# A five-layer graph network with the adjacency as the moving operand instead of the loaded weights

## The chip, the cores and the metric

The kernel runs on one core of a Trainium2 chip. A core has TensorE (PE in the profile; its weight loads are PEld), VectorE (DVE), ScalarE (ACT), GpSimd (POOL), and SyncE (SP), which here issues the DMAs. The metric is the time of one execution in device microseconds (us), the median of several runs. All times below come from those runs or from one profiled execution.

## What is computed

There are N = 3125 nodes with 256 features and 50000 edges, sorted by destination. The reference, cut to what matters:

```python
# stage 0: weighted sum over edges, times W0, residual, layernorm
h  = segment_sum(edge_weight[:, None] * x[src], dst, N)
x1 = layernorm(x + h @ W0.T + b0)
# stage 1: five layers, x0 = x1
out = x1
for _ in range(5):
    agg = segment_sum(out[src], dst, N)
    agg = agg / maximum(deg, 1.0)[:, None]        # deg: edges into each node
    out = relu((0.1 * x1 + 0.9 * agg) @ W1)
result = layernorm(x1 + out)
```

## The kernel before

Nodes lie in NB = 25 blocks of 128. The kernel first builds the dense adjacency of counts, `adj`, in fp16: for destination block d and source block b a 128 x 128 tile with sources on the partitions. In the same **build stage** it makes the weighted adjacency and the sums of stage 0. This takes the first 901 us, in loops over windows of 16 destinations, and ends when DVE has added the last products to `h` (`add_pair`, L710).

The **transition** follows. DVE makes mean and deviation of 5 blocks of `h` at a time (`layernorm_group`), POOL normalizes them (L380), and PE turns each block (`turn_item`, two fp32 transposes) and multiplies it by W1 (`multiply_item`, six products). fp16 alone is too coarse, so every fp32 operand is split into a high and a low fp16 part: ACT copies the high part, DVE subtracts it to get the low part. A product of two such pairs is three matmuls (high x high, high x low, low x high) for each of KC = 2 halves of the features, so six.

The **five layers** use (A x) W = A (x W): what lies in `z` is x W1 of each block, 256 high and 256 low columns. `layer_block` makes one destination block: for each of the 25 source blocks it loads the tile `adj[:, d, b, :]` as weights and moves the 256 high columns, then loads it again and moves 257 columns (the low ones and a column of ones, which sums to the degree). That is 50 matmuls (L975) accumulated in one PSUM bank. After source block 10 of each destination block PE turns the block made before it, and after source block 18 multiplies that by W1, for the next layer. DVE takes the degree's reciprocal (L788, L791), scales the sum and adds 0.1 x1 W1, which SP loads from memory block by block (`base_ring`); ACT applies the relu (L565). The last layer makes no items; DVE adds x1, and layernorms in groups of G = 5 blocks end the kernel. Each engine's instructions run in the order in which they are written, with semaphores between engines; loops are hardware loops (`Fori`).

The core of a layer is this:

```python
for half in range(2):
    width = D + half
    last = nc.tensor.matmul(ps[:, AGG + j, 0:width], adj[:, it * G + j, b, :],
                            z[:, (1 - parity) * NB + b, half * D:half * D + width], ...)
```

## Time and profile before

| | us |
|---|---|
| median of 3 runs | 1759.55 |
| lowest and highest | 1756.76, 1764.29 |
| profiled execution, its own time | 1762.26 |
| its span, first to last instruction | 1760.5 |
| PE busy in the span | 1555.5 (88%) |
| DVE, ACT, POOL busy | 923.0, 804.4, 199.2 |

The span falls in four stages: the build to 901 us, the transition to 959.6, the layers' matmuls to 1747.5, and 13.0 us of tail. The durations that the profile gives to single matmuls include their latency; since they overlap, the distance from one start to the next is the cost of one in a stream.

### The profile page before, as it was taken

Reading aid. Unit: us, or ns where it says so; the run is one execution under the profiler, and the core shown is the slowest. Engines: PE = TensorE matmul, PEld = TensorE weight load, DVE = VectorE, ACT = ScalarE, POOL = GpSimd, SP = SyncE. Lnnn points to the kernel's source line nnn. Section 1 sums busy time; section 2 is a strip of 40 time slices with the busy share of each in tenths; the row PEclk is TensorE's granted clock in tenths of the full one; section 3 lists DMA queues with packets and bytes.
Section 4 is the critical chain, followed back from the end, with each engine's and each line's share of the span. In section 5 each row is a group of like instructions: output and inputs, shape, how many; then the busy total and the mean of one; then the engine's idle time right before and its main releaser. Section 6 shows DMA issues by size and latency. Waiting matters only on the chain.

```text
span 1760.5 us, 46492 instructions
## 1 busy us (share of the span) xinstructions
PE 1555.5 (88%) x13011; PEld 1203.9 (68%) x13012; DVE 923.0 (52%) x3136; ACT 804.4 (46%) x2168; POOL 199.2 (11%) x736
## 2 busy tenths in 40 slices
PE   0677889989888988888866999999999999999997
PEld 0423456656565665666445888888888888888886
DVE  3556789878788887887664222222222222222433
ACT  0357779878788887887654111111111111111000
POOL 1422222222111111111033000000000000000000
PEclk9999999999999999999788999999999999999999
DMA  2000000000000000000013000000000000002002
GB/s 95 1 1 1 1 2 0 1 1 0 1 1 1 1 1 1 1 1 1 1 52 119 22 21 21 19 21 21 21 21 19 19 21 21 21 18 99 22 25 77
DMA packets 29895, 34.85 MB, mean 20 GB/s; under 512 B 2648, under 2 KB 28741, under 8 KB 29672
## 3 DMA queue, kind: packets, MB, share of 16 engines
q1 hardware_dynamic: 29800, 33.88, 5.9%
q14 instruction: 72, 0.59, 0.1%
q8 instruction: 23, 0.38, 0.1%
HBM read 24.12 MB, written 9.75 MB: 19 GB/s over the span
## 4 chain that ended last, share of the span: by engine, by line
PE 77%; DVE 8%; issue 6%; ACT 3%; DVEq 2%; DMA 1%; POOLq 1%; SPq 1%; POOL 0%; ACTq 0%
PE ps L975 40%; PE ps L910 10%; PE ps L400 6%; PE ps L884 5%; PE ps L887 5%; PE ps L890 5%; PE ps L900 4%; PE ps L389 2%; DVE lo_rows L696 1%; DVEq L247 1%; DVE h L710 1%; DMA wgt_raw<-in_edge_weight 1%; DVE key_rows L698 1%; ACT lo_rows L462 1%; ACT wadj L474 1%
## 5 line engine op out<-in xcount | busy, mean ns | idle before, releaser
L975 PE MATMUL ps<-z,adj 128*128 128x256 f16 x6250 | 731.3, 273 | 3.4 <-DVE z L800 2.1
L975 PEld LDWEIGHTS ps<-z,adj 128*128 (+1 forms) x6250 | 609.6, 98 | 90.0 <-issue 4.8
L462 ACT ACTIVATE lo_rows<-lo_rows,scal 128x128 f16<-128x128 f16 x666 | 239.8, 400 | 81.1 <-DVE lo_rows L696 81.0
L884 PE MATMUL ps<-key_rows,lo_rows 128*128 128x400 f16 x666 | 235.0, 353 | 27.3 <-DVE key_rows L698 24.9
L910 PE MATMUL ps<-y,wadjT 128*128 (+1 forms) x1875 | 242.8, 277 | 4.3 <-ACT wadjT L486 2.3
L887 PE MATMUL ps<-key_rows,lo_rows 128*128 128x400 f16 x666 | 235.7, 354 | 2.6 <-ACT lo_rows L462 2.0
L890 PE MATMUL ps<-key_rows,lo_rows 128*128 128x400 f16 x666 | 235.9, 354 | 1.9 <-DVE lo_rows L702 1.0
L696 DVE TENSOR_SCALAR lo_rows<-iota_lo,scal 128x128 f16<-128x128 f16 x666 | 165.7, 249 | 109.7 <-issue 55.5
L910 PEld LDWEIGHTS ps<-y,wadjT 128*128 128x128 f16 x1875 | 182.1, 99 | 53.8 <-ACT wadjT L486 8.9
L363 POOL TENSOR_TENSOR scal<-tab,win_key 128x4 f32 (+1 forms) x666 | 144.9, 219 | 651.2 <-ACT lo_rows L462 273.6
L710 DVE TENSOR_TENSOR h<-ps,h 128x512 f32<-128x512 f32 (+1 forms) x325 | 203.6, 661 | 16.1 <-PE ps L910 15.8
L698 DVE TENSOR_SCALAR key_rows<-iota_key,scal 128x400 f16<-128x400 f16 x666 | 210.9, 317 | 0.5 <-issue 0.5
L427 DVE TENSOR_TENSOR z<-ps,z 128x256 f32 (+1 forms) x126 | 53.5, 425 | 258.5 <-ACT z L423 258.0
L486 ACT ACTIVATE wadjT<-ps 128x512 f16<-128x512 f16 (+1 forms) x325 | 172.2, 576 | 16.5 <-PE ps L900 16.3
L417 DVE TENSOR_TENSOR outT<-ps,outT 128x256 f16<-128x256 f32 x151 | 63.6, 421 | 199.3 <-ACT outT L410 199.3
L900 PE MATMUL ps<-identh,wadj 128*128 128x128 f16 x1250 | 103.3, 222 | 54.5 <-issue 51.8
L423 ACT ACTIVATE z<-ps 128x256 f32 (+1 forms) x126 | 48.2, 383 | 218.4 <-PE ps L400 218.4
L684 DVE TENSOR_TENSOR wadj<-ps,wadj 128x400 f16<-128x400 f32 x200 | 114.1, 570 | 59.0 <-ACT wadj L474 56.2
L565 ACT ACTIVATE outb<-pre 128x256 f32<-128x256 f32 x100 | 41.6, 416 | 210.3 <-DVE pre L794 210.3
L474 ACT ACTIVATE wadj<-ps 128x400 f16<-128x400 f32 x200 | 100.2, 501 | 74.5 <-PE ps L890 67.5
L900 PEld LDWEIGHTS ps<-identh,wadj 128*128 128x128 f16 x1250 | 85.8, 99 | 68.5 <-issue 63.9
L465 ACT ACTIVATE lo_rows<-lo_rows,scal 128x128 f16<-128x128 f16 x333 | 131.0, 393 | 0.0
(117 smaller groups left out, 1111.0 us busy)
## 6 DMA issues: line engine op xcount, KB each, us to landing
base_ring<-base_scratch SPq DMA_DIRECT2D x125, 128.0 KB, 2.0
x_scratch<-h SPq DMA_DIRECT2D x5, 640.0 KB, 2.9
base_scratch<-base_ring SPq DMA_DIRECT2D x25, 128.0 KB, 1.7
h<-x_scratch SPq DMA_DIRECT2D x1, 3200.0 KB, 11.3
h<-in_x SPq DMA_DIRECT2D x1, 3072.0 KB
result<-h SPq DMA_DIRECT2D x4, 640.0 KB
result<-h SPq DMA_DIRECT2D x1, 512.0 KB
w<-in_L_gnn_W SPq DMA_DIRECT2D x1, 256.0 KB, 10.7
```

Of the source, the lines that this page charges most:

```text
L363: nc.gpsimd.tensor_tensor(out=scal[:, s, q, :], in0=tab[:, chunk + q, :], in1=win_key[:, w, :], op=ALU.subtract).then_inc(scal_ready[s][q], 1)
L462: nc.scalar.activation(rows[:, q, 1, :], rows[:, q, 0, :], ACT.Copy, scale=scal[:, s, q, 2:3]).then_inc(wh_made[s][q], 1)
L486: nc.scalar.activation(wadjT[:, q % 2, 0:n], trh[q % 2][:, 0:n], ACT.Copy).then_inc(wadjT_copied, 1)
L696: nc.vector.tensor_scalar(rows[:, q, 0, :], iota_lo[:], scal[:, s, q, 1:2], None, ALU.is_equal).then_inc(lo_made[s][q], 1)
L698: nc.vector.tensor_scalar(key_rows[s][:, q], iota_key[:], scal[:, s, q, 0:1], None, ALU.is_equal).then_inc(key_made[s][q], 1)
L710: nc.vector.tensor_tensor(out=h[:, 2 * q:2 * q + n, :], in0=ps[:, L0B + q % 2, 0:n * D].rearrange("p (b c) -> p b c", c=D), in1=h[:, 2 * q ...
L884: nc.tensor.matmul(ps[:, CNT + side, 0:NB * WIN], lo_rows[s][:, q, 0, :], keys, start=False, stop=True, skip_group_check=True)
L887: nc.tensor.matmul(ps[:, WGT + side, 0:NB * WIN], lo_rows[s][:, q, 1, :], keys, start=False, stop=True, skip_group_check=True)
L890: nc.tensor.matmul(ps[:, WGT + side, 0:NB * WIN], lo_rows[s][:, q, 2, :], keys, start=False, stop=True, skip_group_check=True).then_inc(ro ...
L900: last = nc.tensor.transpose(trh[q % 2][:, b % 2, half, :], wadj[slot][:, half, b, :], identh[:])
L910: last = nc.tensor.matmul(to, wadjT[:, q % 2, b % 2, a, :], y[:, y_at(d) + c, :], start=(n == 0), stop=(n == 2))
L975: last = nc.tensor.matmul(ps[:, AGG + j, 0:width], adj[:, it * G + j, b, :], z[:, (1 - parity) * NB + b, half * D:half * D + width], start ...
```

## The change

The operands of the layers' matmuls change places. The weights loaded are now a half of the features of a source block (`xs`, 128 sources x 128 features, high or low part), and what moves is the adjacency, for GW = 448 destinations at a time. For this `adj` is stored in halves of 64 destinations, 50 of them, and a group of GH = 7 halves is read as 7 runs of 64 elements. NG = 7 groups cover the nodes. The result is the mean's numerator, features on the partitions, destinations along the row; so it is not turned before it is multiplied by W1.

- The order of the two products is changed too: x is aggregated, then multiplied by W1. For each group and each half of the features DVE multiplies by `inv` (0.9 / degree, the same on each partition) and adds 0.1 x1 transposed (`x0T`); ACT and DVE split the result into `hT`; PE multiplies by W1 (`make_blocks`) after 8 source blocks of the next group. ACT and DVE take the relu out of PSUM and split it into `xs` in the same steps.
- `inv` comes from 175 further matmuls ahead of the layers, with ones as weights and all of `adj` moving; DVE turns each group's sums into factors (`mean_factors`), SP stores one row of each, and loads it, spread over the partitions, for each group of each layer.
- `x0T` comes from 50 transposes in layer 0's first group, which ACT scales and SP stores; SP loads 448 columns of it for each group.
- The normalization after stage 0 is on DVE instead of POOL, and the blocks aren't turned or multiplied by W1 there: they are split into `xs` directly.
- All loops over layers and groups are written out instead of `Fori`.

The diff, cut to its core:

```diff
...
-    adj, adj_end = place("adj", (P, NB, NB, P), F16)
+    HALF = P // 2
+    adj, adj_end = place("adj", (P, 2 * NB, NB, HALF), F16)
...
-    ZW = 2 * D + 2
-    z, z_end = place("z", (P, 2 * NB, ZW), F16)
...
+    xs, _ = place("xs", (P, 2, NB, 2, D), F16)
+    h_start = z_start + NB * 2 * D * 2
...
+    GH = 7
+    GW = GH * HALF
+    NG = -(-N // GW)
...
+    hT, o = place("hT", (P, KC, 2, 2 * GW), F16, shared)
+    XR = 5
+    x0T_ring, _ = place("x0T_ring", (P, XR, KC, P), F32, shared)
...
+    x0T, o = place("x0T", (P, KC, GW), F32, o)
+    mean, o = place("mean", (P, GW), F32, o)
...
+    inv, o = place("inv", (P, GW), F32, o)
...
+    ones16_layers, o = place("ones16_layers", (P, P), F16, o)
...
+    x0T_dram = nc.dram_tensor("x0T_scratch", [P, KC, NB * P], F32).ap()
+    inv_dram = nc.dram_tensor("inv_scratch", [NG, GW], F32).ap()
...
-    TB, TB_LAYERS = (5, 4), (5, 5)
+    TB = (5, 4)
+    ZL, X0B, DEGB = 4, (5, 6), (2, 3, 4, 7, 2, 3, 4)
...
+    INV_AFTER = {1: (0, 1), 2: (2, 3), 3: (4, 5), 4: (6,)}
+
+    def group_blocks(g):
+
+        done, known = min(NB, (g + 1) * GW // P) if g < NG - 1 else NB, g * GW // P
+        return [(b, b * P - g // 2 * 2 * GW) for b in range(known, done)]
...
+            for b in range(NB):
+                store_x0T(b)
...
+            for layer in range(LAYERS):
+                for g in range(NG):
+                    if layer + g > 0:
+                        sp.wait_ge(mean_lo, 2 * (layer * NG + g))
+                    sp.dma_start(x0T[:], x0T_dram[:, :, g * GW:(g + 1) * GW]).then_inc(x0T_loaded, 16)
+                    sp.dma_start(inv[:], inv_dram[g:g + 1, :].broadcast_to([P, GW])).then_inc(inv_loaded, 16)
+                if layer == LAYERS - 2:
+                    sp.wait_ge(agg_done, 2 * NG * (LAYERS - 1))
+                    sp.dma_start(h[:], x1_dram).then_inc(x1_loaded, 16)
...
-            for g in range(NB // G):
-                pool.wait_ge(rstd_made, g + 1)
-                for i in range(g * G, (g + 1) * G):
-                    nc.gpsimd.tensor_scalar(h[:, i, :], h[:, i, :], mean_var[:, i, 0:1], rstd[:, i:i + 1],
-                                            ALU.subtract, ALU.mult).then_inc(x1_ready, 1)
...
-                nc.scalar.activation(adj[:, d, :, bass.ds(column, WIN)],
+                nc.scalar.activation(adj[:, d * 2 + column // HALF, :, bass.ds(column % HALF, WIN)],
...
+            act.wait_ge(w1_split, 1)
+            for b in range(NB):
+                act.wait_ge(x0_turned, b + 1)
+                if b >= XR:
+                    act.wait_ge(x0_stored[b % XR], 16 * (b // XR))
+                nc.scalar.activation(x0T_ring[:, b % XR], ps[:, X0B[b % 2], 0:D].rearrange("p (k c) -> p k c", k=KC),
+                                     ACT.Copy, scale=ALPHA).then_inc(x0_copied, 1)
...
+            for layer in range(LAYERS):
+                for g in range(NG):
+                    n = layer * NG + g
+                    at_ = g % 2 * GW
+                    if n >= 2:
+
+                        act.wait_ge(out_done, hT_free(layer, g))
+                    for k in range(KC):
+                        act.wait_ge(meant, 2 * n + k + 1)
+                        nc.scalar.activation(hT[:, k, 0, at_:at_ + GW], x0T[:, k, :], ACT.Copy).then_inc(mean_hi, 1)
+                    if layer < LAYERS - 1:
+                        for b, _ in group_blocks(g):
+                            act.wait_ge(out_done, layer * NB + b + 1)
+                            nc.scalar.activation(xs[:, (layer + 1) % 2, b, 0, :], ps[:, ZL + b % 4, 0:D],
+                                                 ACT.Relu).then_inc(x_hi, 1)
+                    else:
+                        deviation(NB // G + g + 1, len(group_blocks(g)))
...
+                for b in blocks:
+                    last = nc.vector.tensor_scalar(h[:, b, :], h[:, b, :], mean_var[:, b, 0:1], rstd[:, b:b + 1],
+                                                   ALU.subtract, ALU.mult)
+                return last
...
+            def x1_lo(n):
+                for b in range(n * G, (n + 1) * G):
+                    dve.wait_ge(x_hi, b + 1)
+                    nc.vector.tensor_tensor(out=xs[:, 0, b, 1, :], in0=h[:, b, :], in1=xs[:, 0, b, 0, :],
+                                            op=ALU.subtract).then_inc(x_lo, 1)
+
+            def mean_factors(g):
+
+                to = (mean, inv)[g % 2]
+                dve.wait_ge(deg_summed, g + 1)
+                if g >= 2:
+                    dve.wait_ge(inv_stored[g % 2], 16 * (g // 2))
+                link(nc.vector.tensor_scalar(to[:], ps[:, DEGB[g], 0:GW], 1.0, 1 / (1 - ALPHA), ALU.max, ALU.mult))
+                nc.vector.reciprocal(to[:], to[:]).then_inc(inv_made, 1)
...
+            nc.vector.memset(ones16_layers[:], 1.0).then_inc(ones_made, 1)
...
-            layernorm_group(0, 1).then_inc(rstd_made, 1)
-
-            dve.wait_ge(w1_copied, 1)
-            nc.vector.tensor_tensor(out=w1s[:, :, 1, :], in0=w1, in1=w1s[:, :, 0, :], op=ALU.subtract).then_inc(w1_split, 1)
...
-            for i in range(NB + 1):
-                if i % G == 0 and i // G + 1 < NB // G:
-                    layernorm_group(i // G + 1, i // G + 2).then_inc(rstd_made, 1)
-                if i < NB:
-                    split_item_lo(NB + i, i % G)
-                if i > 0:
-                    keep_item_lo(NB + i - 1, (i - 1) % G, z[:, i - 1, :])
...
+            for n in range(NB // G):
+                layernorm(range(n * G, (n + 1) * G), n + 1).then_inc(x1_ready, 1)
+                if n > 0:
+                    x1_lo(n - 1)
+                else:
+                    dve.wait_ge(w1_copied, 1)
+                    nc.vector.tensor_tensor(out=w1s[:, :, 1, :], in0=w1, in1=w1s[:, :, 0, :],
+                                            op=ALU.subtract).then_inc(w1_split, 1)
+                for g in INV_AFTER.get(n, ()):
+                    mean_factors(g)
+            x1_lo(NB // G - 1)
...
+            for layer in range(LAYERS):
+                for g in range(NG):
+                    n = layer * NG + g
+                    at_ = g % 2 * GW
+                    dve.wait_ge(x0T_loaded, 16 * (n + 1))
+                    dve.wait_ge(inv_loaded, 16 * (n + 1))
+                    for k in range(KC):
+                        dve.wait_ge(agg_done, 2 * n + k + 1)
+                        if k > 0:
+                            dve.wait_ge(meant, 2 * n + k)
+                        link(nc.vector.tensor_tensor(out=mean[:], in0=ps[:, AGG + n % 2 * 2 + k, 0:GW], in1=inv[:],
+                                                     op=ALU.mult))
+                        nc.vector.tensor_tensor(out=x0T[:, k, :], in0=x0T[:, k, :], in1=mean[:],
+                                                op=ALU.add).then_inc(meant, 1)
+                    if n >= 2:
+                        dve.wait_ge(out_done, hT_free(layer, g))
+                    for k in range(KC):
+                        dve.wait_ge(mean_hi, 2 * n + k + 1)
+                        nc.vector.tensor_tensor(out=hT[:, k, 1, at_:at_ + GW], in0=x0T[:, k, :],
+                                                in1=hT[:, k, 0, at_:at_ + GW], op=ALU.subtract).then_inc(mean_lo, 1)
+                    blocks = [b for b, _ in group_blocks(g)]
+                    if layer < LAYERS - 1:
+                        for b in blocks:
+                            dve.wait_ge(x_hi, (layer + 1) * NB + b + 1)
+                            nc.vector.scalar_tensor_tensor(
+                                out=xs[:, (layer + 1) % 2, b, 1, :], in0=ps[:, ZL + b % 4, 0:D], scalar=0.0,
+                                in1=xs[:, (layer + 1) % 2, b, 0, :], op0=ALU.max, op1=ALU.subtract).then_inc(x_lo, 1)
...
-            pe.wait_ge(l0_added, count(l0_added, NB * NPAIR))
-            pe.wait_ge(w1_split, 1)
-            for i in range(NB + 1):
-                if i < NB:
-                    pe.wait_ge(x1_ready, count(x1_ready, i + 1))
-                    turn_item(NB + i, i % G, h[:, i, :])
-                if i > 0:
-                    multiply_item(NB + i - 1, (i - 1) % G, w1s)
...
-            def layer_block(layer, parity, it, j, item_too):
...
+            pe.wait_ge(ones_made, 1)
+            pe.wait_ge(wadjT_copied, count(wadjT_copied, NB * NPAIR))
+            for g in range(NG):
+                if g >= 4:
+                    pe.wait_ge(inv_made, g - 3)
                 for b in range(NB):
-                    if b == 10 and item_too:
-                        pe.wait_ge(relu_done, count(relu_done, g + 1))
-                        turn_item(item, j, outb, TB_LAYERS)
-                    if b == 18 and item_too:
-                        multiply_item(item, j, w1s)
-                    if b == NB - 1:
-                        pe.wait_ge(z_lo, count(z_lo, (layer + 2) * NB + 1))
-                    for half in range(2):
-
-                        width = D + half
-                        last = nc.tensor.matmul(ps[:, AGG + j, 0:width], adj[:, it * G + j, b, :],
-                                                z[:, (1 - parity) * NB + b, half * D:half * D + width],
-                                                start=(b == 0 and half == 0), stop=(b == NB - 1 and half == 1),
-                                                skip_group_check=True)
-                last.then_inc(agg_done, 1)
...
+                    last = nc.tensor.matmul(ps[:, DEGB[g], 0:GW], ones16_layers[:], adj[:, g * GH:(g + 1) * GH, b, :],
+                                            start=(b == 0), stop=(b == NB - 1))
+                last.then_inc(deg_summed, 1)
...
+            def make_blocks(layer, g):
+                for b, at_ in group_blocks(g):
+                    if layer < LAYERS - 1 or b < 4:
+                        pe.wait_ge(x_lo, (layer + 1) * NB + max(b - 3, 0))
...
+                    n = 0
+                    for k in range(KC):
+                        for a, c in ((0, 0), (0, 1), (1, 0)):
+                            last = nc.tensor.matmul(ps[:, ZL + b % 4, 0:D], hT[:, k, a, at_:at_ + P], w1s[:, k, c, :],
+                                                    start=(n == 0), stop=(n == 3 * KC - 1))
+                            n += 1
+                    last.then_inc(out_done, 1)
...
+            for layer in range(LAYERS):
+                for g in range(NG):
+                    n = layer * NG + g
...
+                    for b in range(NB):
+                        if b == 8 and n > 0:
+                            pe.wait_ge(mean_lo, 2 * n)
+                            if n == 1:
+                                pe.wait_ge(x0_copied, NB)
+                                pe.wait_ge(inv_made, NG)
+                            make_blocks(*divmod(n - 1, NG))
...
+                        for k in range(KC):
+                            for c in range(2):
+                                last = nc.tensor.matmul(ps[:, AGG + n % 2 * 2 + k, 0:GW], xs[:, layer % 2, b, c, k * P:(k + 1) * P],
+                                                        adj[:, g * GH:(g + 1) * GH, b, :],
+                                                        start=(b == 0 and c == 0), stop=(b == NB - 1 and c == 1),
+                                                        skip_group_check=True)
+                            if b == NB - 1:
+                                last.then_inc(agg_done, 1)
+                        if n == 0:
+                            if b >= 2:
+                                pe.wait_ge(x0_copied, b - 1)
+                            for k in range(KC):
+                                last = nc.tensor.transpose(ps[:, X0B[b % 2], k * P:(k + 1) * P],
+                                                           h[:, b, k * P:(k + 1) * P], identf[:])
+                            last.then_inc(x0_turned, 1)
+            pe.wait_ge(mean_lo, 2 * NG * LAYERS)
+            make_blocks(LAYERS - 1, NG - 1)
```

How it moves instructions, in three places. **First place, PE behind the build stage.** Before, from the last product of stage 0, with `h` the normalized blocks and `outT` their turned halves:

```order
L910 MATMUL ps<-y,wadjT 128x256 x3
L945 REGISTER_ALU
L945 COMPARE_AND_BRANCH
L389 MATMUL ps<-identf,h 128x128 x4
L400 MATMUL ps<-w1s,outT 128x256 x6
L389 MATMUL ps<-identf,h 128x128 x2
```

and now, with the sums of the degrees, then the start of layer 0's first group:

```order
L931 MATMUL ps<-y,wadjT 128x256 x3
L966 REGISTER_ALU
L966 COMPARE_AND_BRANCH
L976 MATMUL ps<-adj,ones_layers 128x448 x175
L1012 MATMUL ps<-adj,xs 128x448 x4
L1022 MATMUL ps<-identf,h 128x128 x2
```

The products with W1 are gone from here, and 175 matmuls of 448 columns stand ahead of the first layer.

**Second place, PE inside a layer.** Before, around the turning of a block (the rows without a tile are register work):

```order
L975 MATMUL ps<-z,adj 128x256
L975 MATMUL ps<-z,adj 128x257
L966 REGISTER_ALU
L387 ISA
L389 MATMUL ps<-identf,outb 128x128 x2
L975 ISA
L975 MATMUL ps<-z,adj 128x256
L975 MATMUL ps<-z,adj 128x257
L975 ISA
```

and now, from 8 source blocks of layer 0's second group on:

```order
L1012 MATMUL ps<-adj,xs 128x448 x32
L989 MATMUL ps<-w1s,hT 128x256 x18
L1012 MATMUL ps<-adj,xs 128x448 x100
L989 MATMUL ps<-w1s,hT 128x256 x24
L1012 MATMUL ps<-adj,xs 128x448 x100
```

Pairs of 256 and 257 columns have become rows of 448, 100 to a group, with 3 or 4 blocks' products with W1 between them, and nothing is turned there.

**Third place, DVE behind the build stage**, at the end of the second layernorm group (stage 1's input). Before:

```order
L757 TENSOR_TENSOR ln<-ln 128x5
L758 TENSOR_TENSOR ln<-ln 128x5
L759 TENSOR_SCALAR ln<-ln 128x5
L760 TENSOR_TENSOR rstd<-ln 128x5
L417 TENSOR_TENSOR outT<-ps,outT 128x256 x2
L427 TENSOR_TENSOR z<-ps,z 128x256
```

and now:

```order
L772 TENSOR_SCALAR h<-h,mean_var,rstd 128x256 x5
L779 TENSOR_TENSOR xs<-h,xs 128x256 x5
L788 TENSOR_SCALAR mean<-ps 128x448
L789 RECIPROCAL mean<-mean 128x448
L788 TENSOR_SCALAR inv<-ps 128x448
L789 RECIPROCAL inv<-inv 128x448
L756 BN_STATS stat<-h 128x6 x5
L759 BN_AGGR mean_var<-stat 128x2 x5
L761 TENSOR_SCALAR ln<-mean_var 128x5
L765 RECIPROCAL ln<-ln 128x5
```

DVE no longer works for PE's items between two layernorm groups; it normalizes, splits and makes factors of 448 columns.

## Rows read from the trace of the kernel before

**Rows 1.** The page: busy tenths and clock in 40 slices, the chain by line.

```profile
PE   0677889989888988888866999999999999999997
...
PEclk9999999999999999999788999999999999999999
...
PE ps L975 40%; PE ps L910 10%; PE ps L400 6%; PE ps L884 5%; PE ps L887 5%; PE ps L890 5%; PE ps L900 4%; PE ps L389 2%; DVE lo_rows L696 1%; DVEq L247 1%; DVE h L710 1%; DMA wgt_raw<-in_edge_weight 1%; DVE key_rows L698 1%; ACT lo_rows L462 1%; ACT wadj L474 1%
```

**Rows 2.** Windows: us, busy us (count) per engine, PEclk, DMA share, GB/s.

```profile
911.00:930.00 19.00, 12.95 (x77) 9.93 (x75) 11.31 (x41) 8.22 (x27) 12.56 (x11) 0.78 0.35 131
...
959.00:964.00 5.00, 4.36 (x25) 3.33 (x26) 0.00 (x0) 0.00 (x0) 0.00 (x0) 0.66 0.34 100
...
1000.00:1700.00 700.00, 698.72 (x6289) 614.79 (x6288) 190.38 (x602) 113.03 (x288) 0.00 (x0) 1.00 0.08 26
...
1747.50:1760.50 13.00, 0.00 (x0) 0.00 (x0) 6.14 (x25) 0.21 (x1) 0.00 (x0) 0.67 0.13 45
```

**Rows 3.** Timeline of PE over one destination block: start us, us, engine, line.

```profile
983.05 0.38 PE L389 MATMUL ps<-identf,outb 128*128 128x128 f32 x2
983.26 1.94 PE L975 MATMUL ps<-z,adj 128*128 128x256 f16 x16
985.04 0.82 PE L400 MATMUL ps<-w1s,outT 128*128 128x256 f16 x6
985.70 3.95 PE L975 MATMUL ps<-z,adj 128*128 128x256 f16 x34
989.48 0.38 PE L389 MATMUL ps<-identf,outb 128*128 128x128 f32 x2
```

**Rows 4.** Timeline of PE, 400-column products in the build stage.

```profile
402.04 0.33 PE L884 MATMUL ps<-key_rows,lo_rows 128*128 128x400 f16 x1
...
403.56 0.60 PE L910 MATMUL ps<-y,wadjT 128*128 x4
```

**Rows 5.** Timeline after the build stage: the last add, first layernorm group.

```profile
900.30 1.02 DVE L710 TENSOR_TENSOR h<-ps,h 128x512 f32<-128x512 f32 x2 [0.17 <-PE ps L910]
...
901.35 1.73 DVE L747 BATCH_NORM_STATS2 stat<-h 128x6 f32<-128x256 f32 x5
...
904.86 0.17 DVE L760 TENSOR_TENSOR rstd<-ln 128x5 f32<-128x5 f32 x1
904.94 0.68 DVE L767 TENSOR_TENSOR w1s<-base_ring,w1s 128x512 f16<-128x512 f32 x1
```

**Rows 6.** Groups of DVE by form: busy us, mean ns of one, idle.

```profile
L791 DVE RECIPROCAL scale<-scale 128x1 f32<-128x1 f32 x125 | 20.5, 164 | 4.6 <-DVE scale L788 0.2
...
L638 DVE TENSOR_TENSOR cand<-active,chunk_no 128x392 f32<-128x392 f32 x4 | 2.3, 567 | 0.1
...
L755 DVE RECIPROCAL ln<-ln 128x5 f32<-128x5 f32 x10 | 1.9, 189 | 2.7 <-ACT ln L528 2.7
L759 DVE TENSOR_SCALAR ln<-ln 128x5 f32<-128x5 f32 x10 | 1.8, 184 | 0.3
...
L634 DVE TENSOR_SCALAR active<-ps,win_no 128x392 f32<-128x392 f32 x2 | 1.3, 626 | 0.1
```

**Rows 7.** Groups of ACT by form.

```profile
L524 ACT ACTIVATE w1s<-base_ring 128x512 f16<-128x512 f32 x1 | 0.6, 621 | 0.0
```

**Rows 8.** Timeline of PE at the start of the layers.

```profile
959.64 4.03 PE L975 MATMUL ps<-z,adj 128*128 128x256 f16 x20 [2.08 <-DVE z L800]
963.46 0.43 PE L389 MATMUL ps<-identf,outb 128*128 128x128 f32 x2
```

**Rows 9.** The page: DMA issues, KB each, median us to landing.

```profile
base_ring<-base_scratch SPq DMA_DIRECT2D x125, 128.0 KB, 2.0
x_scratch<-h SPq DMA_DIRECT2D x5, 640.0 KB, 2.9
base_scratch<-base_ring SPq DMA_DIRECT2D x25, 128.0 KB, 1.7
h<-x_scratch SPq DMA_DIRECT2D x1, 3200.0 KB, 11.3
```

**Rows 10.** Timeline of the end.

```profile
1748.97 1.73 DVE L747 BATCH_NORM_STATS2 stat<-h 128x6 f32<-128x256 f32 x5
...
1752.68 1.70 DVE L822 TENSOR_SCALAR h<-h,mean_var,rstd 128x256 f32<-128x256 f32 x5
...
1754.84 0.36 SPq L308 DMA_DIRECT2D result<-h  x1
```

263 lines of the change are left out of this document (98 added, 165 removed).

## The prediction

> **What bounds the kernel now.** I read the 40 slices first, then the chain, then windows. In the slices [rows 1] PE stands at 6 to 9 tenths through the build, falls to 6 around slices 20 and 21, and stays at 9 from there to the end at full clock. The chain that ended last gives 40% of the span to L975, the layers' adjacency products. From 1000 to 1700 us PE is busy 698.7 of 700.0 us at granted clock 1.00, DVE 190 and ACT 113 [rows 2]: the layers are bound by PE alone. One destination block repeats every 6.43 us (983.05 to 989.48) [rows 3]: two transposes 0.21, 16 + 34 adjacency matmuls in 1.78 + 3.78 us, which is 111.2 ns each, and six products with W1 in 0.66 us, 110 ns each. A column costs 1/2.4 ns at that clock, so 256.5 of them cost 106.9 and 4.3 ns are fixed. Weight loads are beside this work (614.8 us busy in the 700) and not on top of it.
>
> The transition is another thing. The last add ends at 901.3 [rows 5] and the layers' first matmul starts at 959.64 [rows 8]. There PE is busy about two thirds, at clock 0.78 from 911 to 930 [rows 2], and the engines pass each block around.
>
> **The layers after the change.** Before: 5 x 25 x 50 = 6250 matmuls of 256.5 columns. Now: 5 x 7 x 100 = 3500 of 448. Columns are nearly the same, 1.60 against 1.57 million. The nearest row for a long matmul is the build stage's 400 columns: nine from 402.04 to 403.56 [rows 4] are 168.9 ns each, 166.7 of columns and 2.2 fixed. So 448 cost 186.7 + 2.2 = **189 ns**; with the 4.3 fixed of the 256-column rows it is 191, the other end. I take 189, as 400 is nearer to 448. A group of 100 takes 18.9 us, a layer 132.3 against 139.0 before.
>
> The products with W1 stay six per block, 0.66 us. The turning goes: 101 x 0.21 = 21 us off PE in the layers, 50 transposes (5 us) come back in layer 0.
>
> What could put waits into this? After a group ends, DVE makes two multiplies and two adds of 448 columns. L638, 392 columns, is 567 ns [rows 6]; at one column per 0.96 GHz cycle (the ratio of L638 to its length, roughly 1.04 ns) 448 cost 0.63, four 2.6 us with gaps. 0.4 of it begins before the group's end, since the first half is ready two matmuls earlier. Then ACT's copy (L524, 512 columns, 621 ns [rows 7]; 448 about 0.57) and DVE's subtraction 0.65: in all **3.8 us**. PE waits for it only at its ninth source block, 32 x 0.189 = 6.05 us after the group's end. 2.3 us of cover are left, so I cost this at nothing. Without the cover each us costs 34 us over the groups. Queued behind this on DVE and ACT are only the splits of the 3 or 4 blocks just made, about 3 us of a group of 21. SP loads 448 KB of `x0T` and 224 KB of `inv` behind each group; 640 KB land in 2.9 us [rows 9], against 17 us that are free. The 3200 KB for the last layernorm take 11.3 us ahead of such a load; 3.8 + 11.3 + 3 is 18, still under 21.5.
>
> **The transition after the change.** Nothing up to 901.3 moves. From 901.4:
>
> - PE sums degrees: 100 matmuls, 18.9 us, then 75 more, each 25 of which wait for a factor from DVE; the last 25 wait for the third factor, at about 933, and end at about 937. All this lies beside DVE's work.
> - DVE, the layernorm of 5 blocks: statistics to `rstd` 901.35 to 905.03, 3.7 us [rows 5]; now also its five normalizations, 1.70 as L822 shows [rows 10], as POOL's part comes to it: 5.45 with its gaps. Five of these: 27.2.
> - DVE, the W1 split 0.7 [rows 5], and `x1_lo`, 5 subtractions like L822's 1.70, three times before the last layernorm ends: 5.1.
> - DVE, the factors: a scale out of PSUM (L634, 392 columns, 626 ns; 448: 0.68, 0.7 with its gap) and a **reciprocal of 448 columns**. No row shows it. The rows of reciprocals are 1 column, 164 ns, and 5 columns, 189 [rows 6]: 6.25 ns per further column. Straight on, 448 cost 2.96 us. The low end is one column per cycle like L638, 0.63 us. The scalar operation L759, also 5 columns, is 184 in the mean, little less than the reciprocal's 189, and this speaks for the low end; but 1 and 5 columns of the same operation are the nearest rows, and I follow their slope, 2.95. Six factors before the last layernorm ends: 6 x 3.65 = 21.9.
>
> The Trainium skill ("VectorE: DVE Perf Modes", First, the fixed hardware budget) says that the reciprocal is an iterative divide with a repeat count of 8; read as 8 cycles a column at the 0.96 GHz that the skill gives for VectorE ("Trainium Kernel Development and Optimization", NeuronCore Architecture), that is an estimate of 3.7 us, and the sum would be 5 us higher. No row here is long enough to show it.
>
> So the fifth layernorm ends at 901.4 + 27.2 + 0.7 + 5.1 + 21.9 = **956.3**. PE has done source blocks 0 to 2 of layer 0's first group and then waits: its transposes need ACT's copies (`x0_copied`), and ACT comes to these only behind its 25 high parts. The last five of them take about 1.8 us (0.35 each, scaled from L524), a copy 0.4: PE goes on at 958.6. Then 22 source blocks of 4 x 0.189 + 0.21 = 0.97 us: 21.3 and 0.2 for the pair of transposes that stood. PE idled and starts at half clock, as at 959.64, where 20 matmuls took 3.82 us [rows 8], 191 each against 111: 1.6 us lost, 1.8 with the longer matmuls. The group ends at 981.9. `x0T_ring` has 5 slots of 0.97 us, a store of 128 KB lands in 1.7 to 2.0 us [rows 9]: no wait.
>
> Then one stall: the last transpose's copy (0.4), its store (2.0), the first load of `x0T` and `inv` (3.0 to 3.6 with the issues), then DVE's and ACT's 3.8, about 10 us against a cover of 6.05: 4 us, and 1 for the clock. I take **5**, between 0 and 8.
>
> **The sum.** 981.9 + 34 groups x 18.9 (642.6) + 121 blocks x 0.66 (79.9) + 5 = 1709.4, where the last group's matmuls end. The tail before was 13.0 [rows 2]. Now it is 3.8 to `hT`, four blocks of products 2.6 (4.9 at half clock; I take 3.5), 0.6 for the last residual, a layernorm of four 3.3 and 1.4 of normalizing, and 6.1 from the last normalization (1754.38) to the end of the span [rows 2, 10]: 18.7. The span ends at 1728.1, 32.4 under 1760.5. The profiled execution's own 1762.26 becomes 1729.9; the median of the runs shown is 2.7 lower, and gives **1727**.
>
> Where the 32 us come from: the adjacency matmuls give 34, the turning 16 net. Against that, 20 more blocks are multiplied by W1 behind the transition (126 products of blocks less the 25 that stood ahead of the layers, against 121 now) at 13, the stall costs 5 and the tail 6. The transition gives 3 (PE goes on at 958.6 with 3 source blocks done, against 959.6 with none), and 3 us are waits that the layers of before had: 787.9 us between 959.6 and 1747.5 against 785 of their products.
>
> **The rivals.**
>
> A. As above, 1727, alone within 1712 to 1743: 191 ns for 189 adds 7, a worse stall 3, the tail at half clock 2, a dearer reciprocal 5. Chance 0.52.
>
> B. The reciprocal runs at a column per cycle: 6 x 2.32 = 14 less. 1713. For it speaks that every other DVE row scales so; against it the two reciprocal rows. 0.13.
>
> C. The moving adjacency is no longer one run of columns but 7 of 64, 3200 bytes apart, and no moving operand of before was cut so: all rows of PE are contiguous. If each run costs what a matmul's start costs, 2.2 ns, then 6 more starts are 13 ns on each of 3575 matmuls and on the 175: +48, **1775, slower**. It decides from 1.5 ns per further run (32.4 us / 3675 / 6). Against it: ACT writes `adj` in runs of 16 elements, and DVE and ACT show no price for that. 0.12.
>
> D. The chain from sums to `hT` outlasts 6.05 us, as waits between DVE and ACT add up (four hand-overs of 0.2 each would still fit). At 7.0 us: 34 x 0.95 = 32, 1759, no change. 0.08.
>
> E. The ring of `x0T` is served one block at a time, copy and store in turn: 2.1 us per source block instead of 0.97, +25: 1752. SP's queue also holds the factors' stores ahead of it, which fit now. 0.10.
>
> F. A matmul of 448 columns starts the next after no more than one of 256 does, 111 ns: 3500 x 78 ns less, 1454. The row of 400 columns at 168.9 excludes it nearly. 0.01. The Trainium skill ("TensorE: Matmul & The Clock Gate", Back-to-back issue gap) gives such a sustained 131 ns for 512 columns in a stream of loads and matmuls, and the trace of before does not agree.
>
> The remaining 0.04 lie between A and E.
>
> **How the numbers follow.** The likeliest case is A, 1727. The range is 1708 to 1757: it takes in A, B and E with their unknowns, and leaves out C, F and most of D, just under 0.2. A change of 0.5% (8.8 us) is about what a measurement here can tell. Faster: A, B, F, the rest and parts of D and E, 0.79. Same: the rest of D and E, 0.09. Slower: C, 0.12.
>
> **What would show it.** In the changed kernel's profile: the 448-column matmuls start 189 to 191 ns apart (A) or over 198 (C); the reciprocal of 448 columns has a mean of 2.9 us (A) or 0.65 (B); PE idles from about 940 to 958 and again a few us in the second group; at the ninth source block of later groups it doesn't wait for `mean_lo` (else D); copies of `x0T` about 1 us apart (else E); the tail is 18 to 19 us. The forecast would be most wrong if a wait recurs with each group, as any us there counts 34 times.

## The result, and the profile of the changed kernel

The changed kernel takes a median of **1731.07 us** (1728.80 to 1738.88, four runs); the kernel before, on the same chip, 1758.24 (1756.76 to 1764.29, four runs). The ratio is 0.9843 with a 95% interval of 0.9816 to 0.987. The forecast was 1727, range 1708 to 1757. The profiled execution is the changed kernel's slowest: its own time is 1738.88, its span 1737.1.

The page: the same 40 slices as [rows 1], the chain by line, the group that took L975's place with its weight loads, and the two loads that SP makes for each group:

```profile
PE   0677889989888988889777699999999999999996
...
PEclk9989999999989989899999899999999999999998
...
PE ps L1012 38%; PE ps L931 11%; PE ps L905 5%; PE ps L908 5%; PE ps L911 5%; PE ps L989 5%; PE ps L921 4%; DVE lo_rows L706 1%; DVEq L262 1%; DVE h L720 1%; DMA wgt_raw<-in_edge_weight 1%; DVE key_rows L708 1%; ACT wadj L499 1%; ACT lo_rows L487 1%; PE ps L433 1%
...
L1012 PE MATMUL ps<-adj,xs 128*128 128x448 f16 x3500 | 674.2, 353 | 0.0
L1012 PEld LDWEIGHTS ps<-adj,xs 128*128 128x128 f16 x3500 | 343.3, 98 | 311.3 <-issue 2.0
...
x0T<-x0T_scratch SPq DMA_DIRECT2D x35, 448.0 KB, 3.9
inv<-inv_scratch SPq DMA_DIRECT2D x35, 224.0 KB, 3.8
```

The "mean ns of one" of L1012 is 353, since matmuls overlap in the pipe. What one costs is the distance between starts. Windows show the stages (columns as in [rows 2]):

```profile
911.00:930.00 19.00, 19.00 (x102) 9.79 (x101) 18.21 (x47) 3.50 (x11) 0.00 (x0) 1.00 0.17 70
...
949.00:959.00 10.00, 0.00 (x0) 0.00 (x0) 9.55 (x18) 0.40 (x2) 0.00 (x0) 0.54 0.10 38
...
1000.00:1700.00 700.00, 700.00 (x3985) 390.65 (x3984) 189.06 (x396) 77.64 (x171) 0.00 (x0) 1.00 0.12 38
...
1720.00:1738.00 18.00, 4.19 (x24) 2.97 (x24) 7.51 (x25) 0.79 (x2) 0.00 (x0) 0.63 0.08 25
```

From 1000 to 1700 us PE is busy all the time at full clock, as before. Weight loads fell from 614.8 to 390.7 us of the 700. They lie beside the matmuls in both, so this alone should have bought nothing; e3 below, which makes twice as many, bears this out. In the transition the pattern is another one: DVE is busy 18.2 of 19.0 us, and from 949 to 959 it works alone while PE stands and its granted clock falls to 0.54.

**The transition**, from the timeline of all engines (columns: start us, us, engine, line, operation):

```profile
908.29 1.71 DVE L756 BATCH_NORM_STATS2 stat<-h 128x6 f32<-128x256 f32 x5
...
921.22 0.62 DVE L788 TENSOR_SCALAR mean<-ps 128x448 f32<-128x448 f32 x1
921.88 2.95 DVE L789 RECIPROCAL mean<-mean 128x448 f32<-128x448 f32 x1
...
959.75 1.71 DVE L772 TENSOR_SCALAR h<-h,mean_var,rstd 128x256 f32<-128x256 f32 x5
...
963.46 0.69 PE L1022 MATMUL ps<-identf,h 128*128 128x128 f32 x2 [17.01 <-ACT x0T_ring L566]
```

The first line answers to the 901.35 of [rows 5]: the build stage ends at **908.29**, 6.9 us later, though the change's new code lies behind it. The steps of the transition behind it are near the forecast: the reciprocal 2.95 us, the chain on DVE 908.29 to 961.46, 53.2 us (54.9 forecast), and PE back at work 2.0 us later (2.3 forecast), after 17.01 us of idling.

**The first groups.** PE's timeline. 32 matmuls of the second group, then the first products with W1, which wait for `hT`:

```profile
986.88 6.22 PE L1012 MATMUL ps<-adj,xs 128*128 128x448 f16 x32
998.67 4.02 PE L989 MATMUL ps<-w1s,hT 128*128 128x256 f16 x18 [5.58 <-DVE hT L827]
1002.49 13.83 PE L1012 MATMUL ps<-adj,xs 128*128 128x448 f16 x67
...
1107.23 2.78 PE L989 MATMUL ps<-w1s,hT 128*128 128x256 f16 x24
1109.86 19.08 PE L1012 MATMUL ps<-adj,xs 128*128 128x448 f16 x100
1128.77 2.78 PE L989 MATMUL ps<-w1s,hT 128*128 128x256 f16 x24
```

A later group of four blocks repeats every 21.54 us: 100 adjacency matmuls from 1109.86 to 1128.77, 18.91 us or **189.1 ns each**, and 24 products in 2.63, 109.6 ns each, with no wait between. In the second group PE idles 5.58 us, and 18 products at half clock take 3.82 (998.67 to 1002.49) in place of 1.97, together 7.4 us; the clock stays at half for 2.0 us more, which costs the matmuls behind them another 1.0. Two further profiles of the same layers, e11 and e12, show 6.6 us for the wait and the products, and nothing behind. In e11:

```profile
998.33 3.51 PE L989 MATMUL ps<-w1s,hT 128*128 128x256 f16 x18 [5.20 <-DVE hT L827]
```

This is what ended the wait in the changed kernel, with the load before it:

```profile
989.72 0.58 SPq L336 DMA_DIRECT2D x0T<-x0T_scratch  x1
...
994.67 0.62 DVE L819 TENSOR_TENSOR mean<-ps,inv 128x448 f32<-128x448 f32 x1 [26.41 <-DMA inv<-inv_scratch]
```

**The tail**, which answers to [rows 10]:

```profile
1717.81 0.62 DVE L819 TENSOR_TENSOR mean<-ps,inv 128x448 f32<-128x448 f32 x1 [7.43 <-PE ps L1012]
...
1721.81 4.19 PE L989 MATMUL ps<-w1s,hT 128*128 128x256 f16 x24 [3.76 <-DVE hT L827]
...
1729.80 1.38 DVE L772 TENSOR_SCALAR h<-h,mean_var,rstd 128x256 f32<-128x256 f32 x4
...
1731.62 0.35 SPq L348 DMA_DIRECT2D result<-h  x1
```

From the last group's sums (1717.7) to the span's end are 19.4 us. PE waits 3.76 us for the chain over DVE and ACT to `hT`. Each group has this chain; elsewhere the next group's matmuls cover it, and here nothing does.

### The profile page after: what moved, and what is told of

It is laid out like the page before. It is cut to its first block, busy times and chain, and to the rows that moved or that the text cites. A ratio compares the mean times of both kernels' runs of the same rounds, so it can differ in the third digit from the quotient of the medians.

```text
span 1737.1 us, 35189 instructions
## 1 busy us (share of the span) xinstructions
PE 1528.5 (88%) x10228; PEld 932.1 (54%) x10229; DVE 932.6 (54%) x2894; ACT 760.1 (44%) x2012; POOL 170.6 (10%) x711
## 4 chain that ended last, share of the span: by engine, by line
PE 75%; DVE 9%; issue 7%; ACT 3%; DVEq 2%; DMA 1%; POOLq 1%; SPq 1%; POOL 0%; ACTq 0%
PE ps L1012 38%; PE ps L931 11%; PE ps L905 5%; PE ps L908 5%; PE ps L911 5%; PE ps L989 5%; PE ps L921 4%; DVE lo_rows L706 1%; DVEq L262 1%; DVE h L720 1%; DMA wgt_raw<-in_edge_weight 1%; DVE key_rows L708 1%; ACT wadj L499 1%; ACT lo_rows L487 1%; PE ps L433 1%
## 5 line engine op out<-in xcount | busy, mean ns | idle before, releaser
L1012 PE MATMUL ps<-adj,xs 128*128 128x448 f16 x3500 | 674.2, 353 | 0.0
L1012 PEld LDWEIGHTS ps<-adj,xs 128*128 128x128 f16 x3500 | 343.3, 98 | 311.3 <-issue 2.0
L905 PE MATMUL ps<-key_rows,lo_rows 128*128 128x400 f16 x666 | 235.9, 354 | 30.4 <-DVE key_rows L708 28.0
L819 DVE TENSOR_TENSOR mean<-ps,inv 128x448 f32<-128x448 f32 x70 | 43.7, 625 | 406.6 <-PE ps L1012 376.5
L581 ACT ACTIVATE hT<-x0T 128x448 f16<-128x448 f32 x70 | 40.5, 578 | 484.6 <-DVE x0T L821 484.6
L905 PEld LDWEIGHTS ps<-key_rows,lo_rows 128*128 128x128 f16 x666 | 67.0, 101 | 79.6 <-DVE key_rows L708 48.3
L911 PEld LDWEIGHTS ps<-key_rows,lo_rows 128*128 128x128 f16 x666 | 67.7, 102 | 70.9 <-DVE lo_rows L712 23.3
```

The costliest lines, as they stand in the source:

```text
L905: nc.tensor.matmul(ps[:, CNT + side, 0:NB * WIN], lo_rows[s][:, q, 0, :], keys, start=False, stop=True, skip_group_check=True)
L911: nc.tensor.matmul(ps[:, WGT + side, 0:NB * WIN], lo_rows[s][:, q, 2, :], keys, start=False, stop=True, skip_group_check=True).then_inc(ro ...
L1012: last = nc.tensor.matmul(ps[:, AGG + n % 2 * 2 + k, 0:GW], xs[:, layer % 2, b, c, k * P:(k + 1) * P], adj[:, g * GH:(g + 1) * GH, b, :], ...
```

## The experiments

A mark divides each profile, so that a difference in one stage isn't taken for one in another: the **build end** is the start of the first layernorm's statistics, and the **rest** is the span less that. Ratios are to the kernel before on the same chip.

| kernel | median us | ratio (95%) | span | build end | rest |
|---|---|---|---|---|---|
| before | 1758.24 | | 1760.5 | 901.35 | 859.2 |
| changed | 1731.07 | 0.9843 (0.9816 to 0.987) | 1737.1 | 908.29 | 828.8 |
| e11_changed_again | 1735.18 | 0.9859 (0.9835 to 0.9884) | 1734.0 | 908.29 | 825.7 |
| e12_dve_code_shifted | 1732.68 | 0.9864 (0.9845 to 0.9883) | 1730.5 | 903.68 | 826.8 |
| e1_no_reciprocal | 1712.09 | 0.9702 (0.9679 to 0.9726) | 1713.2 | 903.36 | 809.8 |
| e2_products_after_4 | 1763.46 | 1.0011 (0.9995 to 1.0026) | 1762.7 | 902.86 | 859.8 |
| e3_two_of_224 | 1742.24 | 0.9883 (0.9862 to 0.9904) | 1736.0 | 900.22 | 835.8 |
| e4_contiguous_moving | 1729.90 | 0.9806 (0.9783 to 0.9828) | 1734.9 | 908.12 | 826.8 |
| e5_first_load_early | 1728.22 | 0.9812 (0.9783 to 0.984) | 1722.5 | 902.28 | 820.2 |
| e6_short_reciprocal | 1714.59 | 0.9729 (0.97 to 0.9758) | 1714.5 | 904.61 | 809.9 |
| e7_both | 1702.83 | 0.9667 (0.9642 to 0.9693) | 1703.7 | 902.74 | 801.0 |
| e8_before_split_adj | 1758.29 | 0.998 (0.9962 to 0.9999) | 1758.1 | 899.62 | 858.5 |
| e9_turn_twice | 1780.13 | 1.0122 (1.0091 to 1.0154) | 1779.1 | 898.20 | 880.9 |
| e10_before_258 | 1760.42 | 1.0 (0.9986 to 1.0014) | 1758.5 | 899.50 | 859.0 |

The rest behind the build stage is 828.8, 825.7 and 826.8 in three profiles of the changed layers (the changed kernel, e11, e12), **827.1** in the mean; differences below are to that.

**e1: the reciprocal's cost.** L788 and L789 become one operation:

```diff
-link(nc.vector.tensor_scalar(to[:], ps[:, DEGB[g], 0:GW], 1.0, 1 / (1 - ALPHA), ALU.max, ALU.mult))
-nc.vector.reciprocal(to[:], to[:]).then_inc(inv_made, 1)
+nc.vector.tensor_scalar(to[:], ps[:, DEGB[g], 0:GW], 1.0, 1e-6, ALU.max, ALU.mult).then_inc(inv_made, 1)
```

> The changed kernel with the seven reciprocals of 448 columns left out (the factors are then only scaled sums, so the output isn't the reference's). Theory: the transition is set by DVE's chain, in which six reciprocals of 2.95 us stand ahead of the end of the fifth layernorm, so 6 x 2.95 = 17.7 us go, and the time is 1731 - 17.7 = 1713; PE's sums of degrees (33.1 us without waits) end at 941.5 in the trace's time, just before the fifth layernorm would end (943.7). Rival 1: PE is the bound there as soon as DVE is a little faster, and the gain stops at half, 9 us (1722). Rival 2: the transition hides reciprocals behind something else (the stores of x1, ACT's high parts), 1731.

The timeline of e1:

```profile
903.36 1.71 DVE L756 BATCH_NORM_STATS2 stat<-h 128x6 f32<-128x256 f32 x5
...
937.18 1.71 DVE L772 TENSOR_SCALAR h<-h,mean_var,rstd 128x256 f32<-128x256 f32 x5
...
940.88 0.44 PE L1021 MATMUL ps<-identf,h 128*128 128x128 f32 x2 [1.40 <-ACT x0T_ring L566]
```

From the build end to PE's return are 37.5 us instead of 55.2, and its idle time is 1.40 instead of 17.01. PE returns 17.7 us earlier, as six reciprocals at 2.95 are, so each microsecond of them lay on the path. The rest is 809.8, **17.3 less**, and this is a net: as PE stood only 1.40 us it also came back at full clock, and group 0 took 21.7 us from there (940.88 to 962.61) instead of 23.4 (963.46 to 986.88), 1.7 less; about 2 us are lost again further on, in part at the tail's products, around which this profile has 6.8 us at half clock against 3.4 in the changed kernel's.

**e2: the cover over the chain to `hT`.** The products with W1 come after 4 source blocks of the next group, 16 matmuls or 3.0 us, instead of 8:

```diff
-                        if b == 8 and n > 0:
+                        if b == 4 and n > 0:
```

> The changed kernel with the products with W1 after 4 source blocks of the next group instead of 8. The cover for the chain from the sums to hT falls from 6.05 us to 16 x 0.189 = 3.02. Theory: that chain takes 3.8 to 3.9 us, so each of 34 groups now waits 0.8 to 0.9 us: +27 to +31, 1758 to 1762. Rival (the chain is really near 6 us and the cover only just holds): 3 us in each group, +100, 1831. Other rival: the wait is taken up by matmuls already queued, nothing: 1731.

PE's timeline of e2:

```profile
1104.59 2.79 PE L989 MATMUL ps<-w1s,hT 128*128 128x256 f16 x24 [0.73 <-DVE hT L827]
...
1127.03 2.79 PE L989 MATMUL ps<-w1s,hT 128*128 128x256 f16 x24 [0.73 <-DVE hT L827]
```

A group takes 22.44 us instead of 21.54, 0.90 more. (The 0.73 of the row are counted from the end of the last matmul, which includes its latency.) So in distances between starts, in which the cover is counted too, it is 16 x 0.189 + 0.90 = 3.9 us from a group's end to `hT`; the prediction had 3.8. The second group isn't part of this: there the load sets the wait, as in the changed kernel. 33 groups at 0.90 are 29.7 us. The rest is 32.7 us longer; the 3 us between are as much as the rests of equal kernels differ by. The whole gain is gone: the ratio is 1.0011. An edit of one number, which puts less than a microsecond of waiting into each group, costs what all of the change brings.

**e3: what one more matmul costs.** Each 448-column matmul is cut in two, of 256 and 192 columns, with the same weights loaded again:

```diff
-last = nc.tensor.matmul(ps[:, AGG + n % 2 * 2 + k, 0:GW], xs[:, layer % 2, b, c, k * P:(k + 1) * P],
-                        adj[:, g * GH:(g + 1) * GH, b, :],
+for h0, h1 in ((0, 4), (4, 7)):
+    last = nc.tensor.matmul(ps[:, AGG + n % 2 * 2 + k, h0 * HALF:h1 * HALF],
+                            xs[:, layer % 2, b, c, k * P:(k + 1) * P],
+                            adj[:, g * GH + h0:g * GH + h1, b, :],
...
```

> The changed kernel with each matmul of 448 columns cut into one of 256 and one of 192 with the same weights loaded again (7000 instead of 3500 in the layers). Theory A: a matmul costs its columns and 2.2 ns, so 3500 x 2.2 = +8 us, 1739. Theory B: matmuls of 256 columns or fewer have 4.3 ns fixed, as in the kernel before (111.2 ns for 256.5 columns): 2 x 4.3 - 2.2 = 6.4 ns, +22 us, 1753. Theory C: the weight load of 98 ns sets a floor on each matmul: 192 columns then cost 98 instead of 80, 18 to 20 ns more for each pair, +70 us, 1800. If C holds, halving the weight loads is itself part of the gain.

PE's timeline of e3:

```profile
1102.93 19.33 PE L1013 MATMUL ps<-adj,xs 128*128 128x256 f16 x200
1122.10 2.78 PE L989 MATMUL ps<-w1s,hT 128*128 128x256 f16 x24
```

A group's matmuls take 19.17 us against 18.91: 2.6 ns for each of the 100 further ones, and the rest is 8.7 us longer (2.5 ns x 3500). So the fixed cost of a matmul here is 2.5 ns, near the 2.2 of the 400-column rows, and not the 4.3 of [rows 3]. Twice as many matmuls and loads of weights for the same columns give back about a quarter of the gain behind the build stage.

**e4: seven runs or one (rival C).** The matmuls take 448 columns that lie together, so other entries of the adjacency:

```diff
-                                                        adj[:, g * GH:(g + 1) * GH, b, :],
+                                                        adj[:, g * GH + b // 4, b % 4 * 6:b % 4 * 6 + 7, :],
```

> The changed kernel, but the 448 moving columns of each layer matmul are one contiguous stretch of adj instead of 7 runs of 64 (other entries than the right ones are read, so the output isn't the reference's). Theory: 7 runs of 128 bytes cost nothing, 189 ns apart as now, 1731. Rival C of the prediction: each further run costs something; then this kernel is faster by 3500 x 6 x that price, at 0.2 ns each 4 us (1727), at 1 ns 21 us (1710).

PE's timeline of e4:

```profile
1107.68 19.08 PE L1012 MATMUL ps<-adj,xs 128*128 128x448 f16 x100
1126.60 2.78 PE L989 MATMUL ps<-w1s,hT 128*128 128x256 f16 x24
```

18.92 us for 100 against 18.91, and the rest shorter by 0.3. Six further runs of columns cost nothing that these rows can tell: 0.01 us a hundred. Rival C is out.

**e5: the stall of the second group.** SP loads `x0T` and `inv` of group 0 before it has stored all of x1 transposed:

```diff
+                if b == 14:
+                    for j in range(2):
+                        sp.wait_ge(inv_stored[j], 16 * ((NG + 1 - j) // 2))
+                    for j in range(XR):
+                        sp.wait_ge(x0_stored[j], 16)
+                    sp.dma_start(x0T[:], x0T_dram[:, :, 0:GW]).then_inc(x0T_loaded, 16)
+                    sp.dma_start(inv[:], inv_dram[0:1, :].broadcast_to([P, GW])).then_inc(inv_loaded, 16)
...
```

> The changed kernel; SP loads x0T and inv for the first group after the store of source block 14, not after all 25 stores. Theory: the stall of the second group (PE waits 5.6 us for hT, then runs its 18 products with W1 at half clock, 1.5 to 2 us more) comes from the chain last transpose, copy, store, load; without the load in it, hT is there about when PE wants it, so 5.6 + 1.5 = 7 us go: 1724. Rival: DVE's and ACT's chain behind the last store is long enough to keep half of it: 1728.

PE's timeline of e5:

```profile
980.84 6.22 PE L1017 MATMUL ps<-adj,xs 128*128 128x448 f16 x32
986.89 2.13 PE L994 MATMUL ps<-w1s,hT 128*128 128x256 f16 x18
```

No idle time and full clock: 18 products in 2.13 us. The rest is 820.2, 6.9 less, against the 6.6 to 8.4 read in the three profiles of the changed layers. So the late load made all of the stall, and the half clock went with it. The median alone, 1728.22, would have spoken for the rival's 1728; the kernel before took 1760.83 on this chip against 1758.24, and it is the timeline and the rest that decide.

**e6: the same reciprocal in another shape.** The reciprocal's price goes by columns, and the 3136 sums are alike on each partition. So the scaled sums are stored, loaded as 112 partitions x 28 columns, inverted at once and stored; the layers load them as before:

```diff
-                link(nc.vector.tensor_scalar(to[:], ps[:, DEGB[g], 0:GW], 1.0, 1 / (1 - ALPHA), ALU.max, ALU.mult))
-                nc.vector.reciprocal(to[:], to[:]).then_inc(inv_made, 1)
+                nc.vector.tensor_scalar(to[:], ps[:, DEGB[g], 0:GW], 1.0, 1 / (1 - ALPHA), ALU.max, ALU.mult).then_inc(inv_made, 1)
...
+            dve.wait_ge(small_loaded, 16)
+            nc.vector.reciprocal(small[0:SR], small[0:SR]).then_inc(small_made, 1)
```

> The changed kernel with the same mathematics, but the reciprocals are taken once of 112 x 28 instead of seven times of 448 columns: the scaled sums' rows are stored, loaded as 28 columns on 112 partitions, inverted, stored again, beside the first group's matmuls. Theory: as without reciprocals, 6 x 2.95 = 17.7 us go, 1713; one short reciprocal is 164 + 27 x 6.2 = 0.33 us and hidden. Rival: the further DMAs in SP's queue delay the stores of x0T and so ACT's ring of five and PE: each us there comes back, up to 5 us: 1718.

The DMA view of e6 (KB, us from issue to landing):

```profile
small<-deg_scratch SPq DMA_DIRECT2D x1, 12.2 KB, 1.9
```

And its groups of DVE:

```profile
L816 DVE RECIPROCAL small<-small 112x28 f32<-112x28 f32 x1 | 0.3, 329 | 1.9 <-DMA small<-deg_scratch 1.9
```

One reciprocal of 329 ns does the work of seven of 2.95 us. The rest is 809.9, as short as with no reciprocal at all (809.8).

**e7: both.** e5 and e6 together.

```diff
+                if b == 1:
...
+                    sp.dma_start(small[0:SR], deg_dram.rearrange("g w -> (g w)").rearrange("(p c) -> p c", c=SM)).then_inc(small_loaded, 16)
...
+                if b == 14:
+                    sp.wait_ge(small_stored, 16)
...
+                    sp.dma_start(x0T[:], x0T_dram[:, :, 0:GW]).then_inc(x0T_loaded, 16)
```

> Both: the short reciprocal and the early first load. Theory: the two gains lie one behind the other on PE's chain and add, 17.7 + 7 = 25: 1706. Rival: they share something (the load now waits for the late factors), and only the larger stays: 1713.

PE's timeline of e7:

```profile
940.26 0.44 PE L1039 MATMUL ps<-identf,h 128*128 128x128 f32 x2 [1.40 <-ACT x0T_ring L582]
...
968.04 2.13 PE L1006 MATMUL ps<-w1s,hT 128*128 128x256 f16 x18
```

The rest is 801.0: 26.1 less, 2 us more than 17.2 + 6.9 = 24.1. This is within what the rests of equal kernels differ by (3.1 among the three); up to the end of the second group's first products the sum comes out. From the build end to there are 93.4 us in e11 and e12 (94.2 in the changed kernel), 74.6 in e1, 86.6 in e5 and 67.3 in e7: 18.8, 6.8 and 26.1 less, so 25.6 by the sum and 26.1 together. **1702.83 us**, ratio 0.9667, is the best of all and 28 us under the changed kernel.

**e8: adjacency in halves, layers as before.** The changed kernel's layout, written the same way by ACT, with before's layers:

```diff
-    adj, adj_end = place("adj", (P, NB, NB, P), F16)
+    HALF = P // 2
+    adj, adj_end = place("adj", (P, 2 * NB, NB, HALF), F16)
...
-                nc.scalar.activation(adj[:, d, :, bass.ds(column, WIN)],
+                nc.scalar.activation(adj[:, d * 2 + column // HALF, :, bass.ds(column % HALF, WIN)],
```

> The kernel before with adj stored in halves of 64 destinations, as the changed kernel does; the layers' loaded weights are then 128 contiguous elements of a half (not the right entries, so the output isn't the reference's). Theory: the layout costs the build stage nothing, the time is that of before, 1758, and the 6.9 us by which the build stage of the changed kernel's profiled execution ended later come from the granted clock of that execution. Rival: ACT's writes in runs at another stride, or the adjacency's place, slow the build stage by up to 7 us: 1765.

Build end 899.62, no later than before's 901.35; ratio 0.998. The layout is free and isn't what makes the build stage longer.

**e9: the price of turning.** The kernel before, with the two transposes of each block in the layers made twice:

```diff
-            for k in range(KC):
+            for k in (range(KC) if tb is TB else (0, 1, 0, 1)):
```

> The kernel before with the two transposes of each item in the layers done twice, into the same place. Theory: the turning costs PE 0.21 us for two transposes, nothing hides it, so 101 x 0.21 = +21 us, 1780; that is what leaves the layers in the changed kernel. Rival: part of it lies in gaps that PE has anyway around the turning, less than half, +10 or less: 1769.

PE's timeline of e9:

```profile
1200.71 0.60 PE L389 MATMUL ps<-identf,outb 128*128 128x128 f32 x4
...
1207.37 0.60 PE L389 MATMUL ps<-identf,outb 128*128 128x128 f32 x4
```

A block takes 6.66 us instead of 6.44, and the rest is **21.7 longer** (880.9 against 859.2). Turning once more costs what the sum took off for not turning at all: the term of 21 us for 101 turned blocks holds.

**e10: is it the odd width?** Before's low half moves 257 columns, an odd number that ends off a 4-byte boundary, and its fixed cost is 4.3 ns. Here it is 258:

```diff
-                        width = D + half
+                        width = D + 2 * half
```

> The kernel before with the second matmul of each pair 258 instead of 257 columns wide (the column of ones twice; the result is the same). The matmuls of before cost 4.3 ns beyond their columns, those of 448, of 256 and of 192 in the changed kernel about 2.5. Theory: it is the odd width, 257, that costs; with 258 a destination block's 50 matmuls take (25 x 256 + 25 x 258) / 2.4 GHz + 50 x 2.5 = 5.48 us instead of 5.57, and 125 of them 11 us less: 1748. Rival 1: the width plays no part (it is the weight loads, one per 256 columns), then the added column costs 0.4 ns per second matmul, +1 us: 1760. Rival 2: it is the change of tile between the pairs; the same, 1760.

PE's timeline of e10:

```profile
1200.80 0.38 PE L389 MATMUL ps<-identf,outb 128*128 128x128 f32 x2
...
1207.23 0.38 PE L389 MATMUL ps<-identf,outb 128*128 128x128 f32 x2
```

6.43 us a block, as before. The width isn't it. Neither is a load of weights for every 256 columns (rival 1): e3 has one for every 256 or 192, and 2.5 ns. What the trace of before adds is that 4.3 is a mean of two levels: from 1000 to 1700 us 31% of its adjacency matmuls start the next one 108 to 110 ns later, which is 2 ns above their columns' time, and nearly all others 111 to 115 ns. In the changed kernel every such distance is 189 or 190. Rival 2, the change of tile, and the hardware loop around before's matmuls, which the changed kernel writes out, stay untested.

**e11: the changed kernel again**, unchanged.

> The changed kernel itself once more, next to the kernel before on this chip. In the experiments so far the build stage, whose code is the same in all, ended between 900.2 and 908.3 us with the granted clock. Theory: the gain is what the traces show from the end of the build stage on, 859.2 - 828.8 = 30 us, and the ratio is 0.983, as the first profiled execution had the longest build stage by chance. Rival: the change lengthens the build stage by some us, and the ratio stays at 0.984 to 0.986 with a build stage of 905 to 908.

Median 1735.18, ratio 0.9859 (0.9835 to 0.9884): the rival holds, and the theory's 0.983 lies just outside. The build end is 908.29 again. The waits of DVE between 90 and 890 us show where something is lost: at 20 places DVE pauses, and these views name no other engine for it (`issue`). The line is (waiting operation, what ended it, us in all, count, longest us). The waits of before:

```profile
DVE lo_rows L696 <- issue: 55.0, 20, 4.6
```

Of the changed kernel:

```profile
DVE lo_rows L706 <- issue: 59.8, 20, 5.0
```

One of the 20, in the timeline of before and then of the changed kernel:

```profile
260.36 0.25 DVE L696 TENSOR_SCALAR lo_rows<-iota_lo,scal 128x128 f16<-128x128 f16 x1 [4.03 <-issue]
```

```profile
258.00 0.26 DVE L706 TENSOR_SCALAR lo_rows<-iota_lo,scal 128x128 f16<-128x128 f16 x1 [4.67 <-issue]
```

Ten of the 20 are long (3.8 to 4.6 us in before, 4.1 to 5.0 in the changed kernel), the other ten 0.7 to 2.4 and alike in both. What fills them stands in the records of DVE's sequencer, which the chain calls DVEq: before each block it loads the bounds of the block's windows into registers. The view by source line has this load, of before and of the changed kernel (ns min/median/max):

```profile
L247 DVEq TENSOR_LOAD <-bounds x25: 1825/1832/1837, 115.0 to 867.5; - x25
```

```profile
L262 DVEq TENSOR_LOAD <-bounds x25: 1825/1833/1837, 113.0 to 874.4; - x25
```

A long pause is a turn of the hardware loop over blocks and has three parts: 2.7 to 3.1 us from the loop's branch to its next instruction, 1.83 us of load, and then the time to the next register instruction, which is 0.04 us in before and about 0.4, at times 0.6, in the changed kernel. Over the 25 loads, load and time behind it come to 46.7 us in each kernel with before's code and to 51.0 to 52.3 in those with the changed one; the branch parts are alike (30.5 to 31.2, and 30.4 to 31.4). So nearly all of the 5 us arise between the register load and the instruction behind it.

**e12: is it where DVE's code lies?** 128 empty instructions on DVE, ahead of the build stage, move its loops in memory:

```diff
+            pad = nc.alloc_semaphore("pad")
+            for _ in range(128):
+                nc.vector.nop().then_inc(pad, 1)
             dve.wait_ge(edges_in, 6 * 16)
```

> The changed kernel with 128 empty instructions on DVE ahead of its first wait, where it is idle for 26 us anyway: they cost no time there, and shift all of DVE's later code. What it asks: in every kernel with the code of before, DVE's pauses at the start of the build stage's blocks that no other engine ends come to 55 us (20 pauses in a trace), and in every kernel with the changed code to 60 us, while DVE's instructions in that stage are the same. Theory: where the loop's code lies in the instruction stream or memory sets the length of these pauses; shifted by 128 instructions the sum moves by over 2 us either way from 60, and the median from 1735 with it, by about as much. Rival: the place of DVE's own code plays no part (the length or place of the other engines' code, or something else in the changed program), the sum stays at 59.8 to 60.9 and the time at 1731 to 1735.

The waits of e12:

```profile
DVE lo_rows L709 <- issue: 61.4, 20, 4.9
```

The theory asked for a move of over 2 us from 60; it is 61.4, a little over the rival's 60.9 too. The pauses aren't shorter, while the build end is 903.68, 4.6 us earlier than in e11 with its 60.9 us of pauses. So a shift of DVE's code by 128 instructions doesn't remove what was added, and the pauses alone don't set the build end.

## Why the prediction was right, point by point

The forecast was right in its sign, its size and its mechanism (A). The measured median is 4 us above it, and in the main these come from a step outside the layers.

**"Nothing up to 901.3 moves": this step failed.** Four profiles with before's code end the build stage at 898.2 to 901.35, mean 899.7. The ten with the changed layers end it at 900.2 to 908.3, mean 904.5: **4.8 us later**. Behind the build end the gain is 859.2 - 827.1 = 32.1 us; the forecast was 32.4. 32.1 - 4.8 = 27.3 us is what the medians give (1758.24 - 1731.07 = 27.2). The pauses of DVE came to 54.9 to 55.5 us in the kernels with before's code and 59.8 to 61.4 in those with the changed one, which is the amount on average, but by e12 and e3 (60.1 us of pauses and a build end at 900.22) not profile by profile. The granted clock goes with the scatter: up to its build end PE was at half clock for 109.2 us in the changed kernel, 99.0 in e11, 95.6 in e12 and 81.9 in e3. A straight fit through the 14 profiles gives 0.22 us for each of these us and 3.4 (standard error 1.1) for the changed code; the other 1.3 of the 4.8 are that PE was at half clock for 96.6 us in the mean against 90.4. Whether the pauses cause that too isn't shown. What in the changed program adds the 0.4 us behind a register load is **open**: e8 excludes the layout, and a shift of DVE's code alone (e12) didn't remove it. The queues that bring instructions moved more (46 packets and 0.75 MB on q8 against 23 and 0.38), but in e3, with 1.20 MB there, the pauses are no longer than in the others. A kernel of before with its layers' loops written out, which would have tried the length of the code by itself, wasn't run.

**The matmuls: right.** 189.1 ns for 448 columns, 189 forecast from the 400-column rows [rows 4]. 6250 x 111.2 = 695.0 us became 3500 x 189.1 = 661.9, 33.1 less (34 forecast). 14.7 of it are columns, as the column of ones and most of the padding of 25 blocks to 128 went (1.60 to 1.57 million), and 18.4 are fixed costs (695.0 - 668.0 of columns against 661.9 - 653.3). Of those the smaller number of matmuls explains 2750 x 4.3 = 11.8, and 6.6 is that the fixed cost itself fell. Why before's adjacency matmuls had 4.3 ns in the mean, and the long and cut ones here 2.2 to 2.5 (the products with W1 2.9), is **open**; e10 excludes the width, and e3 the mere number. So the 2.2 for 448 columns was taken from the right row, but a part of the gain, these 6.6 us, comes from a difference between two rows for which the prediction gave no cause. The seven runs are free (e4), which was the one way to a slower kernel with a chance above 0.1.

**The turning: right** (21 us, e9 21.7). **The cover: right**: 3.9 us of chain under 6.05 (e2), no wait in any later group. Rival D needed 2.1 us more.

**The transition: right to 2 us.** DVE's chain took 53.2 us against 54.9: a factor's two operations with their gaps are 3.5 and not 3.65 (0.9 in all), and the layernorm of five blocks 5.3 and not 5.45 (0.7). Within it the reciprocal came out at 2.95, in spite of the misleading scalar row of [rows 6]. The slope was right; that it is right to the hundredth is luck, as it came from two means 25 ns apart, each rounded to 1 ns, taken 443 columns further; rival B falls with it, and e1 shows that it stood on the path. PE's return after that took 2.0 (2.3), the rest of group 0 23.4 (23.3). Rival E, the ring, did not appear.

**The stall: mis-sized**, 6.6 to 8.4 in three profiles against 5. The first load was costed at 3.0 to 3.6 us from one DMA of 640 KB; it took 5.0 from issue to the landing of the second (989.72 to 994.67). And the idle PE came back at half clock: 1.85 lost on the products and 1.0 behind them in the changed kernel, 1.4 in all in e11 and e12, instead of 1. e5 shows that the stall can be had for nothing. **The tail**: 19.4 against 18.7, its products 4.19 us, in part at half clock, where 3.5 were taken.

**How near is luck in part.** Behind the build end 32.1 us against 32.4 is nearer than its terms: the transition came out 2 us shorter, the stall and the tail about 2 to 4 longer, and the two cancel.

**Slips in the working, none in the sum.** The products of before's layers are 695.0 + 21.2 + 101 x 0.66 = 782.9 us by [rows 3] and not 785, so in the account of the 32 us 5 are waits and 2 the transition, not 3 and 3. Rival C's 3575 matmuls are 3500, and 3675 with the 175, with which its 48 us were worked out. 1.04 ns a column isn't the ratio of L638 to its length (567 / 392 = 1.45, fixed part included); the 0.63 us taken for 448 columns was right all the same, 0.62 measured (L819).

## What to carry to other kernels

When one engine is busy to the last per cent, count instructions times the distance between their starts, not their busy time: the weight loads, 88% of the time before and 56% after, told nothing. Before a chain of other engines is put under such work, compute its cover in microseconds and count how often it recurs; here 0.9 us without cover in each group was the whole gain (e2). An operation whose price goes by columns, on data alike on all partitions, should be reshaped over the partitions first, even through memory: 329 ns and two small transfers in place of seven times 2.95 us (e6).

## What the runs showed of the hardware

- **The reciprocal's columns.** 1 column 164 ns, 5 189 [rows 6], 28 329 (e6), 448 2953: (2953 - 164) / 447 = 6.24 ns a column, and by this slope 28 would be 332. The scaling of L788 next to it takes 0.62 us for its 448, a fifth. The Trainium skill ("VectorE: DVE Perf Modes", First, the fixed hardware budget) has a repeat count of 8 for it; with the 0.96 GHz of the Trainium skill's "Trainium Kernel Development and Optimization" (NeuronCore Architecture) 6.24 ns are 6.0 cycles. That stands against the prediction's reading of the count as 8 cycles a column, which the page doesn't state.
- **A long matmul.** 448 columns 189.1 ns, so 2.4 ns above the columns' own time, and the Trainium skill's sustained 131 ns for 512 columns ("TensorE: Matmul & The Clock Gate", Back-to-back issue gap) is not what a stream of loads and matmuls does here: 448 columns take longer than it gives for 512. The same section's N / 2.4 + 2.5, which it keeps for the isolated matmul, is what this stream shows.
- **Runs in the moving operand.** Seven runs of 64 columns, 3200 bytes apart, or one: 18.91 and 18.92 us a hundred.
- **The clock after a pause.** After PE stood 5.58 us its next 18 products ran at half clock, 3.82 us for 1.97; in e11, after 5.20 us, only in part, 3.35 us; in e5, without the pause, at full clock. Where PE stood 1.40 us (e1) it came back at full clock, granted 1.00 from 900 to 960.
- **Turns of a hardware loop.** At each of ten turns DVE stood 3.8 to 4.6 us, of which 2.7 to 3.1 lie between the loop's branch and its next instruction and 1.83 are a load of bounds into registers. A change elsewhere in the program added about 0.4 us behind that load, some 5 us over the stage.
